# A two-lane recurrent block: the first front in another order, one lane's normalisation on VectorE

## The chip, the cores and the metric

The kernel runs on one core of a Trainium2 chip. The time is device time in microseconds (us) of one execution. Three runs of the kernel before took 686.57, 687.59 and 688.86 us, median 687.59. A fourth execution was taken with the hardware profiler: 684.94 us, of which the span from its first to its last instruction is 683.1 us.

## The reference, cut to what matters

There are 32 sequences of 256 tokens, 128 features wide. Two blocks follow each other; each multiplies an attention-like branch by a gate and adds the result to x:

```
xn = layernorm(x)
s  = L0_attn(xn);  g = silu(L0_ffn(xn));  x = x + s * g
xn = layernorm(x)
s  = L1_attn(xn);  g = silu(L1_ffn(xn));  x = x + s * g
```

In the first block, L0_attn normalises once more (gain ln_g, bias ln_b), computes a decay `sigmoid(-(xn Wx Ww + bw))`, keys k, values v and `r = sigmoid(xn Wr)`, and runs the recurrence `state = decay * state + k v^T`, `out = r . state`. L0_ffn is a mixture of 8 experts: `sigmoid(xn . router)`, the two largest kept and scaled to sum to one, and `square(relu(xn W1_e)) W2_e` of each expert weighted by them. The second block is linear attention (relu of q and k, 16 heads) with a layer norm behind it, and a feed-forward part over x and its predecessor in time.

## The kernel before

**Tiling.** 512 tokens (four tiles of 128) make a lane, two lanes make a turn, and eight turns cover the input. Every buffer exists once for each lane (`g` = 0 or 1). Each engine has its own program, written out by hand in the order in which it runs; semaphores tie them together. Nothing is scheduled by a planner: the order in the code is the order on the engine, and an instruction that waits holds up everything behind it on that engine.

**Stages of a turn.** The *front* of a turn normalises x twice: statistics on VectorE (`front_stats`, which ends in the semaphore `mv0`), two powers of -1/2 on GpSimd (`front_rstd`, L1155, semaphore `rstd0`), a bias on VectorE (`front_bias`, L932), then `xn` and `zn` on ScalarE (`front_norm`, L652 and L657). TensorE transposes both (`front_turned`, L372). ScalarE copies the transposes out (`front_first`): `xnT` feeds the router and the experts, `znT` the recurrence. TensorE then multiplies (`front_products`, L377) for decay, k and r, and for the router (`route`, L393). VectorE picks the two largest router values (`front_route`), GpSimd takes the square root of their shares (`front_root`, L1191), VectorE spreads them and turns them round into `rootT`; the SP queue stores `rootT` to a scratch array in DRAM and loads it back, broadcast to all partitions, as the experts' weights `cw_b`. Meanwhile GpSimd forms `rk` and `rd` (L1198, L1203), ScalarE places `rd` in `rF` (`front_r`, L685) and rounds `xnT` to `xnT_hi` (`front_hi`, L678), and GpSimd forms the remainder `xnT_lo` (L1208). GpSimd's `start` then makes the first totals of the decays (L1167) and grows k by one level (`grow_k`, L1179).

The *main* part alternates eight levels of the recurrence (L422, then growing k on GpSimd and r on VectorE for the next level) with the eight experts (L436 to L438, weighted on VectorE at L870, squared on ScalarE, L445). The first thing TensorE does in main is level 1, which waits for GpSimd's L1179 of `start`. The *tail* is the second block.

**Overlap.** In turn i the front of turn i+1 runs beside main and tail of turn i, and its statistics are taken a turn earlier still. Only the front of turn 0 has nothing beside it; it stands ahead of `turn(0)` in each engine's program, and GpSimd also takes the powers for turn 1 in it (`front_rstd(1)`, ahead of `start(0)`). The tail of the last turn likewise has nothing beside it.

**Matmul banks.** TensorE writes into eight banks, four names for each lane. `FILLS` lists what goes through each bank in a turn; entry n+1 may be written when entry n has been copied out.

**Waits by name.** `ready` waits for a result, `full` for a filled bank, `drained` for a bank that was copied out, `writable` for the right to write one. `early_loaded` counts the first weight load; `w1_split` counts the two halves of the split of w1, which lies in the same memory as `vw` of lane 1, so that ScalarE waits for it before `front_values`.

Of the kernel before, what the change touches and what calls it, by code (L numbers as in the profile page):

```python
# [51 lines left out]
FILLS = {  # L52
    "c0": ["xnT", "decay", "r", "vw_hi", "level0", "level2", "level4", "level6"],
    "c1": ["znT", "k", "route", "vw_lo", "diag", "level1", "level3", "level5", "level7"],
    "h": [f"h{e}" for e in range(E)] + ["y", "q", "kv_hi", "ffn_r", "ffn_v", "ctx_hi"],
# [37 lines left out]
def build(nc, x, w, out):  # L93
# [3 lines left out]
    with ExitStack() as ctx:  # L97
# [167 lines left out]
        def drains(ins, g, name):  # L265
            ins.then_inc(free[WHERE[name][0]][g], 1)
# [91 lines left out]
        def _(pe):  # L358
# [138 lines left out]
            def front_products(i):  # L497
                for g in both:
                    drained(pe, i, g, "znT")
                    product(i, g, "decay", w_decay[:], znT[g][:])  # L500
                    product(i, g, "k", WT["Wk0"][:], znT[g][:])
                for g in both:
                    product(i, g, "r", WT["Wr0"][:], znT[g][:])
                for g in both:
                    route(i, g)

# [109 lines left out]
        def _(act):  # L616
# [43 lines left out]
            def front_first(i):  # L660
                for g in both:
                    drain(i, g, "xnT", xnT[g][:], ACT.Copy)
                    drain(i, g, "znT", znT[g][:], ACT.Identity, bias=WT["ln_b"][:], scale=WT["ln_g"][:])
                for g in both:

                    drain(i, g, "decay", decay[g][:], ACT.Sigmoid, bias=neg_bw[:], scale=-1.0)
                    drain(i, g, "k", kF[g][:], ACT.Copy)
                for g in both:
                    drain(i, g, "r", r_sig[g][:], ACT.Sigmoid)
                for g in both:  # L670
                    full(act, i, g, "route")
                    drains(af(probs[g][:, :, 0:E], at("route", g)[:, 0:TILES * E].rearrange(
                        "p (j e) -> p j e", e=E), ACT.Sigmoid), g, "route")

# [79 lines left out]

            for g in both:
                front_norm(0, g)
            act.wait_ge(early_loaded, 16)
# [7 lines left out]
            front_first(0)  # L765
            front_hi(0)
            front_r(0)
            act.wait_ge(w1_split, 2)
            for g in both:
                front_values(0, g)  # L770
            act.wait_ge(loaded, 32)

# [31 lines left out]
        def _(dve):  # L804
# [255 lines left out]
            for g in both:  # L1060
                front_bias(0, g)
            for g in both:
                last = nc.vector.memset(a_diag[g][:], 0.0)
# [13 lines left out]
            front_route(0)  # L1077
            for g in both:
                front_diag(0, g)
            dve.wait_ge(loaded, 32)  # L1080
# [9 lines left out]
            front_root(0)  # L1090
            for g in both:
                front_stats(1, g)
            start_grow(0)

# [38 lines left out]
        def _(pool):  # L1133
# [8 lines left out]
            pool.wait_ge(dve_set, 1)  # L1142
            pool.wait_ge(early_loaded, 16)

# [110 lines left out]
            pool.wait_ge(w1_split, 1)  # L1255
            tt(w1_lo[:], w1, w1_hi[:].bitcast(F32), ALU.subtract).then_inc(w1_split, 1)
            front_rk(0)
            front_r(0)
            front_root(0)
            front_lo(0)  # L1260
            for g in both:
                front_rstd(1, g)
            start(0)

# [18 lines left out]
            tail_gate(TURNS - 1)  # L1283
            tail_gate1(TURNS - 1)
            for g in both:
                tail_sum(TURNS - 1, g)
            for g in both:
                tail_rstd2(TURNS - 1, g)
# [50 lines left out]
```

## Time and profile before

| | before |
|---|---|
| three runs | 686.57, 687.59, 688.86 us; median 687.59 |
| the profiled execution | 684.94 us, span 683.1 us |
| TensorE matmul busy | 624.9 us (91%) |
| weight loads busy | 545.0 us (80%) |
| VectorE busy | 556.1 us (81%) |
| ScalarE busy | 376.8 us (55%) |
| GpSimd busy | 347.8 us (51%) |
| mean granted TensorE clock | 0.967 |

PE is TensorE's matmul, PEld its weight loads, DVE VectorE, ACT ScalarE, POOL GpSimd, SP the queue that issues the DMAs. A line number such as L1155 is one of the kernel before. A matrix product in 32-bit floats stands in the trace as two instructions, so eight products of the router are sixteen rows. A row's "[a <-b]" says that the engine stood idle for a us before it, until b was done. Times on POOL are rough.

In the page's 40 slices of 17 us, TensorE is busy for nine tenths or more of every slice from 51 to 632 us; the first three slices show 3, 8 and 2 tenths, the last three 6, 9 and 0.

### The profile page before, as it was taken

The numbers are of one execution on the slowest core, as the hardware profiler recorded it, in microseconds if no ns is written. First come the engines' busy times: TensorE is split into PE (matmuls) and PEld (weight loads), VectorE is DVE, ScalarE is ACT, GpSimd is POOL, SyncE is SP. The second block draws the span as 40 slices with busy tenths as digits, with TensorE's granted clock in tenths as the row PEclk, the third lists the DMA queues.
The fourth block names the chain that finished last, engine by engine and source line by source line (L and its number), as shares of the span: only waits on it lengthen the run. The fifth ranks groups of instructions, "written<-read, shape, count | busy, mean of one in ns | idle before, by whom it ended". The sixth has DMA issues, their size and how long they took to land. (4 is left out here: it accounts for less than half of the span.)

```text
span 683.1 us, 13540 instructions
## 1 busy us (share of the span) xinstructions
PE 624.9 (91%) x4198; PEld 545.0 (80%) x4198; DVE 556.1 (81%) x1516; ACT 376.8 (55%) x774; POOL 347.8 (51%) x383
## 2 busy tenths in 40 slices
PE   3829999999999999999999999999999999999690
PEld 2628988899788988889788997889788997889670
DVE  3469659997989878997899979898889978698836
ACT  5606458367564466456583557555673675624361
POOL 4563325853566525844457536754448535465205
PEclk9959999999999999999999999999999999999895
DMA  7034111430243120440323211440313301331101
GB/s 231 7 105 122 56 32 26 133 93 17 77 126 86 37 83 14 133 109 0 92 88 99 61 47 46 125 114 9 92 45 110 93 15 47 125 89 37 32 1 31
DMA packets 47452, 49.22 MB, mean 72 GB/s; under 512 B 5952, under 2 KB 30528, under 8 KB 47296
## 3 DMA queue, kind: packets, MB, share of 16 engines
q1 hardware_dynamic: 47424, 48.89, 25.1%
q8 instruction: 13, 0.21, 0.1%
q14 instruction: 15, 0.12, 0.1%
HBM read 44.42 MB, written 4.46 MB: 72 GB/s over the span
## 5 line engine op out<-in xcount | busy, mean ns | idle before, releaser
L632 ACT ACTIVATE act_sq<-u 128x512 f32<-128x512 f32 x128 | 77.0, 626 | 165.7 <-DVE u L870 128.8
L1179 POOL TENSOR_TENSOR kF<-kF,tot 128x256 f32<-128x256 f32 x96 | 82.6, 872 | 108.3 <-PE bank_c L422 107.6
L422 PE MATMUL bank_c<-rF,kF 128*128 128x128 f32 x896 | 113.5, 280 | 16.5 <-POOL kF L1179 12.0
L445 PEld LDWEIGHTS bank_y<-late,act_sq 128*128 128x128 f32 x1024 | 124.2, 192 | 5.5
L445 PE MATMUL bank_y<-late,act_sq 128*128 128x128 f32 x1024 | 124.6, 275 | 0.0
L422 PEld LDWEIGHTS bank_c<-rF,kF 128*128 128x128 f32 x896 | 107.1, 194 | 19.2 <-issue 19.1
L870 DVE SCALAR_TENSOR_TENSOR u<-bank_h,cw_b 128x512 f32<-128x512 f32 x128 | 83.6, 683 | 20.6 <-PE bank_h L438 19.3
L861 DVE TENSOR_TENSOR rF<-rF,tot 128x512 f32<-128x512 f32 x96 | 74.2, 795 | 10.4 <-PE bank_c L422 9.9
L847 DVE COPY_PREDICATED a_diag<-late,bank_c 128x512 f32<-128x512 uint32 x80 | 71.2, 962 | 0.0
L1150 POOL TENSOR_TENSOR rs<-ve,minus_half 128x4 f32<-128x4 f32 x32 | 32.6, 1019 | 58.4 <-DVE ve L829 58.1
L436 PE MATMUL bank_h<-xnT_hi,w_hi 128*128 128x512 f32 x128 | 57.7, 451 | 0.7
L1251 POOL TENSOR_TENSOR o_out<-att,x 128x512 f32<-128x512 f32 x16 | 20.8, 1298 | 59.0 <-DVE att L1056 59.0
L438 PE MATMUL bank_h<-xnT_lo,w_hi 128*128 128x512 f32 x128 | 50.5, 395 | 0.0
L437 PE MATMUL bank_h<-xnT_hi,w_lo 128*128 128x512 f32 x128 | 50.5, 394 | 0.0
L1208 POOL TENSOR_TENSOR xnT_lo<-u,xnT_hi 128x512 fp32r<-128x512 f32 x16 | 20.1, 1276 | 47.5 <-ACT xnT_hi L678 47.5
L1191 POOL TENSOR_TENSOR share<-share,plus_half 128x8 f32<-128x8 f32 x16 | 28.1, 1772 | 16.0 <-DVE share L893 16.0
L464 PE MATMUL bank_h<-vw,a_diag 128*128 128x128 f32 x256 | 33.8, 275 | 0.0
L833 DVE TENSOR_SCALAR xn<-x,mv,rs 128x128 f32<-128x128 f32 x64 | 31.4, 554 | 1.0
L436 PEld LDWEIGHTS bank_h<-xnT_hi,w_hi 128*128 128x128 f32 x128 | 24.2, 189 | 9.6 <-DVE u L870 4.8
L384 PE MATMUL bank_c<-w_vo,act_sq 128*128 128x256 f32 x128 | 31.6, 404 | 0.0
L464 PEld LDWEIGHTS bank_h<-vw,a_diag 128*128 128x128 f32 x256 | 31.1, 192 | 0.0
L377 PE MATMUL bank_c<-act_sq,early 128*128 128x512 f32 x64 | 30.7, 602 | 0.0
(152 smaller groups left out, 1398.6 us busy)
## 6 DMA issues: line engine op xcount, KB each, us to landing
cw_b<-cw_rows SPq DMA_DIRECT2D x128, 256.0 KB, 4.2
x_in<-x SPq DMA_DIRECT2D x16, 256.0 KB, 3.1
x_res<-x SPq DMA_DIRECT2D x16, 256.0 KB, 3.0
out<-o_out SPq DMA_DIRECT2D x16, 256.0 KB, 2.3
late<-in_late SPq DMA_DIRECT2D x1, 1192.0 KB, 8.7
cw_rows<-rootT SPq DMA_DIRECT2D x64, 4.0 KB, 1.4
vw<-in_w SPq DMA_DIRECT2D x1, 512.0 KB, 6.7
early<-in_early SPq DMA_DIRECT2D x1, 456.0 KB, 6.0
```

The lines of the kernel that those rows point to most:

```text
L422: last = mm(ps[:, j * P:(j + 1) * P], kF[g][:, j * P:(j + 1) * P], q, start=True, stop=True)
L436: mm(o, w1_hi[:, cols], xnT_hi[g][:], start=True, stop=False)
L437: mm(o, w1_lo[:, cols], xnT_hi[g][:], start=False, stop=False)
L438: fills(mm(o, w1_hi[:, cols], xnT_lo[g][:], start=False, stop=True), g, name)
L445: last = mm(at("moe", g)[:, j * P:(j + 1) * P], act_sq[g][:, j * P:(j + 1) * P], w2[:, e, :], start=(e == 0 and j == 0), stop=(e == E - 1) ...
L464: last = mm(o, s, v, start=(n == 0), stop=(n == len(parts) - 1))
L632: af(act_sq[g][:], u[g][:], ACT.Square).then_inc(done["act_sq"][g], 1)
L847: ins = nc.vector.copy_predicated(o, m, ps)
L861: tt(right, right, left_tot, ALU.mult).then_inc(done["rF_level"][g], 1)
L870: drains(stt(u[g][:], at(f"h{e}", g)[:], 0.0, cw_b[n][g][:], ALU.max, ALU.mult), g, f"h{e}")
L1150: tt(rs[g][:], ve[g][:], minus_half[:, 0, :], ALU.pow).then_inc(done[name][g], 1)
L1179: tt(left, left, pairs(g, l)[:, :, 1:2].to_broadcast([P, G // (2 * half), half]), ALU.mult).then_inc(done["kF_level"][g], 1)
```

## The change

The diff touches the order of the front, mostly of turn 0, and the end of the last turn:

1. The router's product stands right behind xn's and zn's transposes on TensorE, ahead of decay, k and r, and moves from bank c1 to bank c0; ScalarE's sigmoid of it (`probs`) moves likewise. This holds for every turn.
2. In the first front, lane 1's `xn` and `zn` are computed on VectorE; ScalarE keeps lane 0.
3. GpSimd no longer waits for the first weight load ahead of its first powers.
4. In the first front ScalarE's order behind `r` becomes values, `rF`, `xnT_hi` (it was `xnT_hi`, `rF`, values).
5. In the first front GpSimd takes the root of the shares ahead of `rk` and `rd`, and the powers for turn 1 behind `start(0)`.
6. In the first front VectorE splits the biases (`bkv_*`) ahead of placing the diagonal (`front_diag`), and takes turn 1's statistics behind `start_grow(0)`.
7. At the end of the last turn GpSimd adds `ysum` ahead of multiplying `gate1`.

The diff, cut to its core:

```diff
 FILLS = {
-    "c0": ["xnT", "decay", "r", "vw_hi", "level0", "level2", "level4", "level6"],
-    "c1": ["znT", "k", "route", "vw_lo", "diag", "level1", "level3", "level5", "level7"],
+    "c0": ["xnT", "route", "decay", "r", "vw_hi", "level0", "level2", "level4", "level6"],
+    "c1": ["znT", "k", "vw_lo", "diag", "level1", "level3", "level5", "level7"],
...
             def front_products(i):
                 for g in both:
+                    route(i, g)
+                for g in both:
                     drained(pe, i, g, "znT")
...
-                for g in both:
-                    route(i, g)
...
# ScalarE, first front
-            for g in both:
-                front_norm(0, g)
+            front_norm(0, 0)
...
             front_first(0)
+            act.wait_ge(w1_split, 2)
+            for g in both:
+                front_values(0, g)
+            front_r(0)
             front_hi(0)
-            front_r(0)
-            act.wait_ge(w1_split, 2)
-            for g in both:
-                front_values(0, g)
...
# VectorE, first front
             for g in both:
                 front_bias(0, g)
+            ready(dve, 0, 1, "bias0")
+            for j in range(TILES):
+                last = ts(xn[1][:, j, :], x_in[1][:, j, :], rs_x[1][:, 0, j:j + 1], bias_x[1][:, j:j + 1],
+                          ALU.mult, ALU.add)
+            last.then_inc(done["xn"][1], 1)
+            ready(dve, 0, 1, "xn")
+            for j in range(TILES):
+                last = ts(zn[1][:, j, :], xn[1][:, j, :], rs_x[1][:, 1, j:j + 1], None, ALU.mult)
+            last.then_inc(done["zn"][1], 1)
...
             front_route(0)
-            for g in both:
-                front_diag(0, g)
...
             front_root(0)
             for g in both:
+                front_diag(0, g)
+            start_grow(0)
+            for g in both:
                 front_stats(1, g)
-            start_grow(0)
# GpSimd, first front
             pool.wait_ge(dve_set, 1)
-            pool.wait_ge(early_loaded, 16)
...
+            front_root(0)
             front_rk(0)
             front_r(0)
-            front_root(0)
             front_lo(0)
+            start(0)
             for g in both:
                 front_rstd(1, g)
-            start(0)
# GpSimd, end of the last turn
             tail_gate(TURNS - 1)
+            for g in both:
+                tail_sum(TURNS - 1, g)
             tail_gate1(TURNS - 1)
-            for g in both:
-                tail_sum(TURNS - 1, g)
             for g in both:
                 tail_rstd2(TURNS - 1, g)
```

On GpSimd, in the first front of the kernel before, the program runs (rs_x are the powers, tot and kF the first totals and the first growth of k; line numbers are those of each kernel):

```order
L1155 TENSOR_TENSOR rs_x<-ve_x,minus_half 128x8 x2
L1256 TENSOR_TENSOR w_lo<-vw,w_hi 128x1024
L1198 TENSOR_TENSOR rk<-r_sig,kF 128x512 x2
L1203 TENSOR_TENSOR rd<-r_sig,decay 128x512 x2
L1191 TENSOR_TENSOR share<-share,plus_half 128x8 x2
L1208 TENSOR_TENSOR xnT_lo<-u,xnT_hi 128x512 x2
L1155 TENSOR_TENSOR rs_x<-ve_x,minus_half 128x8 x2
L1167 TENSOR_TENSOR tot_0<-decay 128x256
L1167 TENSOR_TENSOR tot_1<-decay 128x256
L1179 TENSOR_TENSOR kF<-kF,decay 128x256 x2
```

On GpSimd, in the same place of the changed kernel:

```order
L1162 TENSOR_TENSOR rs_x<-ve_x,minus_half 128x8 x2
L1263 TENSOR_TENSOR w_lo<-vw,w_hi 128x1024
L1198 TENSOR_TENSOR share<-share,plus_half 128x8 x2
L1205 TENSOR_TENSOR rk<-r_sig,kF 128x512 x2
L1210 TENSOR_TENSOR rd<-r_sig,decay 128x512 x2
L1215 TENSOR_TENSOR xnT_lo<-u,xnT_hi 128x512 x2
L1174 TENSOR_TENSOR tot_0<-decay 128x256
L1174 TENSOR_TENSOR tot_1<-decay 128x256
L1186 TENSOR_TENSOR kF<-kF,decay 128x256 x2
L1162 TENSOR_TENSOR rs_x<-ve_x,minus_half 128x8 x2
```

The root of the shares moved up by two steps, and turn 1's powers moved behind the first growth of k.

On ScalarE, in the first front, from the sigmoid of r on (a piece of the difference; decay and kF stand ahead of it):

```order
 L625 ACTIVATE kF<-bank_c 128x512
 L625 ACTIVATE r_sig<-bank_c 128x512 x2
-L672 ACTIVATE probs<-bank_c 128x4x8 x2
+L625 ACTIVATE vw<-bank_c 128x512 x4
+L685 ACTIVATE rF<-rd 64x512 x4
 L678 ACTIVATE xnT_hi<-u 128x512 x2
-L685 ACTIVATE rF<-rd 64x512 x4
-L625 ACTIVATE vw<-bank_c 128x512 x4
 L632 ACTIVATE act_sq<-u 128x512 x4
```

The values are drained first, and `xnT_hi` comes last; `probs` went ahead of decay.

## Rows read from the trace of the kernel before

**Rows 1.** Stretches: us from:to, length, busy of PE, PEld, DVE, ACT, POOL, PEclk, DMA.

```profile
36.00:48.00 12.00, 0.23 (x2) 0.00 (x0) 8.43 (x37) 0.00 (x0) 7.06 (x8) 0.50 0.16 46
...
166.00:244.00 78.00, 76.40 (x527) 67.08 (x526) 69.32 (x188) 46.62 (x97) 42.82 (x47) 1.00 0.26 75
```

**Rows 2.** Timeline of the opening, PE: start, length, instruction, count, idle before it.

```profile
17.59 2.05 PE L377 MATMUL bank_c<-act_sq,w_decay 128*128 128x512 f32 x2 [0.80 <-ACT act_sq L625]
...
21.74 2.74 PE L377 MATMUL bank_c<-act_sq,early 128*128 128x512 f32 x6
24.32 1.85 PE L393 MATMUL bank_c<-early,u 128*128 128x8 f32 x16
...
48.21 3.52 PE L422 MATMUL bank_c<-rF,kF 128*128 128x128 f32 x16 [11.97 <-POOL kF L1179]
```

**Rows 3.** Timeline of the opening, POOL.

```profile
7.93 3.26 POOL L1155 TENSOR_TENSOR rs_x<-ve_x,minus_half 128x8 f32<-128x8 f32 x2 [3.19 <-DMA early<-in_early]
...
24.34 2.50 POOL L1198 TENSOR_TENSOR rk<-r_sig,kF 128x512 f32<-128x512 f32 x2 [4.58 <-ACT r_sig L625]
...
31.64 3.31 POOL L1191 TENSOR_TENSOR share<-share,plus_half 128x8 f32<-128x8 f32 x2 [2.34 <-DVE share L893]
34.91 2.54 POOL L1208 TENSOR_TENSOR xnT_lo<-u,xnT_hi 128x512 fp32r<-128x512 f32 x2
41.91 1.64 POOL L1155 TENSOR_TENSOR rs_x<-ve_x,minus_half 128x8 f32<-128x8 f32 x1 [4.47 <-DVE ve_x L927]
...
46.03 1.18 POOL L1167 TENSOR_TENSOR tot<-decay 128x256 f32<-128x256 f32 x2
```

**Rows 4.** Timeline of the opening, DVE.

```profile
7.89 0.17 DVE L927 TENSOR_SCALAR ve_x<-inv_x 128x4 f32<-128x4 f32 x1
...
26.95 1.13 DVE L883 SCALAR_TENSOR_TENSOR den<-top 128x4 f32<-128x4 f32 x1
...
43.17 0.17 DVE L924 TENSOR_SCALAR ve_x<-mv_x 128x4 f32<-128x4 f32 x1
...
52.46 1.39 DVE L870 SCALAR_TENSOR_TENSOR u<-bank_h,cw_b 128x512 f32<-128x512 f32 x2 [7.29 <-PE bank_h L438]
```

**Rows 5.** Timeline of the opening, ACT.

```profile
9.82 1.65 ACT L652 ACTIVATE xn<-x_in,bias_x,rs_x 128x128 f32<-128x128 f32 x4 [7.58 <-DVE bias_x L932]
11.50 1.28 ACT L657 ACTIVATE zn<-xn,rs_x 128x128 f32<-128x128 f32 x4
...
25.31 0.20 ACT L672 ACTIVATE probs<-bank_c 128x32 f32<-128x32 f32 x1 [0.19 <-PE bank_c L393]
...
28.10 2.59 ACT L685 ACTIVATE rF<-rd 64x512 f32<-64x512 f32 x4 [0.66 <-POOL rd L1203]
```

**Rows 6.** The SP queue's first expert weights, and the page's line on them.

```profile
43.32 24.22 SPq L309 DMA_DIRECT2D cw_b<-cw_rows  x16
...
cw_b<-cw_rows SPq DMA_DIRECT2D x128, 256.0 KB, 4.2
```

**Rows 7.** Waits of PE from 84 to 650 us: total us, times, longest.

```profile
PE bank_y L372 <- DVE xn L833: 8.5, 8, 5.5
```

**Rows 8.** Timeline of one steady turn, DVE and POOL.

```profile
177.07 4.31 DVE L833 TENSOR_SCALAR xn<-x,mv,rs 128x128 f32<-128x128 f32 x8
...
178.80 2.50 POOL L1198 TENSOR_TENSOR rk<-r_sig,kF 128x512 f32<-128x512 f32 x2 [0.53 <-ACT r_sig L625]
...
195.55 2.51 POOL L1208 TENSOR_TENSOR xnT_lo<-u,xnT_hi 128x512 fp32r<-128x512 f32 x2 [6.36 <-ACT xnT_hi L678]
```

**Rows 9.** Timeline of the end, POOL and ACT.

```profile
665.16 2.50 POOL L1237 TENSOR_TENSOR gate<-sig,f 128x512 f32<-128x512 f32 x2 [17.12 <-ACT sig L753]
667.61 2.54 POOL L1242 TENSOR_TENSOR ysum<-att,xn 128x512 f32<-128x512 f32 x2
670.60 1.02 POOL L1150 TENSOR_TENSOR rs<-ve,minus_half 128x4 f32<-128x4 f32 x1 [0.46 <-DVE ve L829]
...
672.13 3.19 ACT L695 ACTIVATE att<-ysum,bias_y,rs 128x128 f32<-128x128 f32 x8 [6.16 <-DVE bias_y L1046]
```

More of the change, by code:

```diff
@@ L664, in front_first @@
                 for g in both:
+                    full(act, i, g, "route")
+                    drains(af(probs[g][:, :, 0:E], at("route", g)[:, 0:TILES * E].rearrange(
+                        "p (j e) -> p j e", e=E), ACT.Sigmoid), g, "route")
+                for g in both:
                     drain(i, g, "decay", decay[g][:], ACT.Sigmoid, bias=neg_bw[:], scale=-1.0)
@@ L669, in front_first @@
                     drain(i, g, "r", r_sig[g][:], ACT.Sigmoid)
-                for g in both:
-                    full(act, i, g, "route")
-                    drains(af(probs[g][:, :, 0:E], at("route", g)[:, 0:TILES * E].rearrange(
-                        "p (j e) -> p j e", e=E), ACT.Sigmoid), g, "route")
             def front_hi(i):
@@ L765, in _ @@
             front_first(0)
-            front_hi(0)
-            front_r(0)
             act.wait_ge(w1_split, 2)
@@ L770, in _ @@
                 front_values(0, g)
+            front_r(0)
+            front_hi(0)
             act.wait_ge(loaded, 32)
@@ L1283, in _ @@
             tail_gate(TURNS - 1)
-            tail_gate1(TURNS - 1)
             for g in both:
                 tail_sum(TURNS - 1, g)
+            tail_gate1(TURNS - 1)
             for g in both:
```

## The prediction

> **What bounds the kernel now.** I read the table of stretches first. In a steady turn TensorE is busy 76.40 of 78 us and no other engine comes near; from 36 to 48 us it does 0.23 us of work [rows 1]. So two rules hold. What is taken out of the stretch ahead of the first main part comes off the time whole, because behind it TensorE works through without a break; and what is taken from any other engine in a steady turn is worth only the waits of TensorE that it ends, 1.6 us in a turn at most. The reader should then look at the end of that early gap: TensorE's level 1 at 48.21 waits 11.97 us for POOL's L1179 [rows 2]. So the opening is a chain that ends on POOL, and its timeline is the next view [rows 3]: POOL waits 4.58 us for r, 2.34 for the shares, and from the end of xnT_lo (34.91 + 2.54 = 37.45) to the first totals (46.03) it spends 8.58 us on turn 1's powers and on waiting for the statistics behind them.
>
> **The opening, step by step.** The likeliest new course, in the span's time, each time an estimate from the rows named:
>
> The first powers no longer wait 3.19 us for the first weight load [rows 3]. A power takes 3.26 / 2 = 1.63, and lane 0's moments are done before VectorE turns to lane 1, so lane 0's power ends at or before the time at which VectorE ends lane 1's statistics, 7.89 + 0.17 = 8.06 [rows 4]. Only then can VectorE make the bias: 8.2, and ScalarE starts xn at 8.3 instead of 9.82 [rows 5]: 1.5 us.
>
> ScalarE no longer does lane 1's xn and zn, 1.65 + 1.28 = 2.93 us [rows 5]. VectorE does them from 9.9 on, behind lane 1's power. The trace has no such use of VectorE; its nearest rows are eight normalising instructions in 4.31 us [rows 8], partly beside POOL, so 4.3 us is the upper end and 2.4 what I take, since POOL stands idle there (w1's split hangs on VectorE). Lane 1 is then ready at 12.4, at worst 14.2, against 15.6. The most that ScalarE's copies can move is 1.5 + 2.93 = 4.4 us; TensorE's transposes of lane 1 come in behind lane 0's, so I take 3.4. VectorE's memsets and w1's split queue behind it; who waits for them is POOL's half of the split and then ScalarE's values, which TensorE delivers only after r.
>
> The router's sixteen matmuls now stand ahead of the products: 1.85 us [rows 2], twice that at the lower clock. The first product started at 17.59; it now starts at 17.6 - 3.4 + 1.85 = 16.0, or 17.9 at the lower clock. I take 16.5 to 17. Five products at 2.74 / 3 = 0.91 us put lane 0's r at about 22, at worst 24 (now 24.3).
>
> The router's probabilities come at about 17 instead of 25.3 [rows 5]. From there VectorE needs 31.64 - 25.3 = 6.3 us to the shares now. In this it was held up: an instruction on four columns took 1.13 us beside POOL [rows 4], against 0.17 for the like elsewhere, and the second lane's probabilities came half of the router's 1.85 us later. Without POOL beside it I take 3.5 to 4.5, so the shares are there at about 20.8 and POOL's roots (3.31 us [rows 3]) end at 24.1. Then rk and rd start, 0.2 us earlier than now: the root does not gain time here, it moves into a wait of POOL's.
>
> POOL's rk and rd take 5.0 us, to 29.1. ScalarE places rd in rF, 0.65 us for each of four pieces [rows 5], so the last ends at 29.1 + 1.3 = 30.4, and only then rounds xnT: about 0.55 us for lane 0. POOL's xnT_lo starts at 31.0, having waited 1.9 us that it does not wait now, and ends at 33.5 (now 37.45). The totals follow at once, since the powers for turn 1 stand behind: 33.5 instead of 46.03, 12.5 us. Level 1 follows as before 2.2 us later, at 35.7.
>
> Bounds: if the shares come 3.5 us later (lower clock, VectorE held up again), 9 us remain; if rk starts as soon as r is there (22.5), 14 us.
>
> **What could take it back in turn 0.** The powers for turn 1 (3.26 us) now stand ahead of growing k by level 1, which waits for level 1 on TensorE, half of 3.52 us for lane 0 [rows 2]. So k comes up to 1.5 us late; the bound is 0 to 1.5 and I take 0, because between level 1 and level 2 TensorE has the experts. Turn 1's statistics on VectorE now stand behind the diagonal and rF and beside POOL's lo, totals and k. Four small instructions of a lane may each be held up a POOL instruction (the 1.13 us row); VectorE then reaches the first expert's weighting at 37 to 39.5, and TensorE delivers that at 35.7 + 52.46 - 48.21 = 40.0 [rows 4]. I take 0.3 us for it, bounds 0 to 2. The experts' weights: the first is issued at 43.32 and takes 4.2 us [rows 6], so 4.9 us ahead of its use at 52.46. The new rootT stands behind root and bias split on VectorE, beside rk and rd; if it comes at 26 to 29 the weights' issue is at 30 to 33, landed by 34.5 to 37.5, still ahead of 40.0.
>
> The Trainium skill's "SBUF — State Buffer", section "SBUF: two separate sides", says that GpSimd and certain VectorE instructions take a port pair as an exclusive lock for the whole instruction. The row of 1.13 us fits it; but a VectorE instruction inside a power of POOL's (41.91 to 43.55) took 0.17 us [rows 3, 4], so here the powers do not lock. By the rule taken whole, lane 1's last statistics would wait for lane 0's power, 0.3 us, and the sum would be 0.3 us smaller.
>
> **The steady turns.** TensorE waits for xn of the second block, 8 times, 8.5 us, of which 5.5 once at the end: 3.0 us in seven turns, 0.43 each [rows 7]. The wait comes from VectorE's eight instructions (177.07 to 181.38) that run into POOL's rk at 178.80 [rows 8]. With the router's product ahead, r comes 1.85 us later, and so rk: 180.6. VectorE is through by then, or nearly (2.4 us of work and a wait for the second power). I take 0.4 us for each of seven turns: 2.8, bounds 0 (the wait turns up again at a later step) and 3.0. The cost: rk, rd and the root end no later than now, since the root waits for the shares anyway; behind it xnT_lo waits 6.36 us for ScalarE [rows 8], which covers 1.85 three times over.
>
> **The end.** POOL's gate multiplication (2.50 us) ran while POOL waited for the attention [rows 9]. Now ysum may start a little before 667.61 [rows 9], but its second half waits for lane 1's attention, so I let it end where it ends now, at 670.15; then the gates run until 672.65. The power rs, at 670.60 now, stands behind them: 2.05 us later. ScalarE's last normalisation (672.13) follows it, and so does the rest; it followed the power's end, 671.62, by 0.5 us, of which 0.2 is the usual hand-over by VectorE's bias, and the other 0.3 go. I take +1.65 us, bounds 1.2 and 2.05. This part makes the kernel slower.
>
> **Sum.** -12.5 + 0.3 - 2.8 + 1.65 = -13.35 us against the profiled execution's 684.94 us (span 683.1): 671.6. The three runs have a median of 687.59, 2.65 above it; I predict on that: 687.6 - 13.4 = 674.2.
>
> **Rivals.**
>
> *The clock stays low in the opening.* A product took 2.05 us for two matmuls at 17.59, and 0.91 at 21.74 [rows 2]: 1.2 and then 2.4 GHz. In the new order TensorE starts 1.5 us earlier and its first work is transposes and a product of eight columns. If it rises as late as now, between 17.6 and 21.7, route takes 3.7, the shares come at 22.6, the roots end at 25.9 instead of 24.1: 1.8 us less. If it does not rise until the products are done, r comes at 17.9 + 5 x 1.82 (twice 0.91) + 0.6 = 27.6: 3.5 us less. I price it at 3: 677.2. For it speaks that all before the products, with gaps, had not brought the rise; against it that the new order has fewer gaps. The skill's "TensorE: Matmul & The Clock Gate", section "What's actually happening", says that the default is the throttled state and activity releases it; by it the new order would rise earlier, and the gap ahead of level 1, four instead of twelve us, might leave part of its 3.52 us at the higher clock, a gain of up to 1.5 us.
>
> *VectorE becomes the bound of the opening.* Root, diagonal, rF and statistics pile up behind each other beside POOL's work; if ten small instructions each wait 1.1 us, VectorE is 11 us longer on its way from the roots to the first weighting, of which its idle 7.29 us [rows 4] and some more are cover; I price it at 2.5: 676.7. The wait would show on TensorE's second expert, for VectorE.
>
> *The steady turns give nothing.* VectorE's release comes, and TensorE waits as long at level 2 or for the first weighting: 677.0.
>
> *Slower.* POOL loses 1.85 us in each turn because xnT_lo's 6.36 us of slack is not there when r is late (rF, on ScalarE ahead of xnT_hi, waits for rd), and level 1 waits for k in every turn. It outweighs the opening once a turn loses more than (12.2 - 1.65) / 7 = 1.5 us; at the full 1.85 it is 687.6 - 12.2 + 1.65 + 13.0 = 690.1. Against it: rd ends at 185.6 in the new order and ScalarE uses it only 6 us later.
>
> **How the numbers follow.** Forecast 674.2 with its own range 671 to 676: 0.62. Clock low, 677.2: 0.13. VectorE the bound, 676.7: 0.11. Steady turns nothing, 677.0: 0.08. Slower: 0.03. The rest, 0.03, gains less than 2 us for a reason not seen. The range 669.5 to 678.5 takes in, below, the opening's 14, the turns' 3.0 and the end's 1.2 (671.8) and 2.3 us for what the three runs differ by; above, the three smaller gains and 1.3 us for the same. A measurement of this kernel can tell 0.3%, 2.1 us, from no change: faster 0.94, same 0.03, slower 0.03.
>
> **What would show it.** Right: level 1 at 35 to 37 us, straight behind POOL's first growth of k; POOL's rk behind its roots, with no wait for r; TensorE without the 0.43 us for xn in each turn; rs at the end 1.9 us behind its input, POOL's gates ahead of it. Wrong: level 1 later than 39, a new wait of TensorE for VectorE behind the first expert, or a turn longer than now.

## The result and the profile after

Six runs of the changed kernel took 667.08 to 670.3 us, median 667.99; six of the kernel before beside them 685.25 to 688.86, median 686.62. The ratio is 0.9738 (95% interval 0.9721 to 0.9756): 18.6 us were gained where 13.4 were forecast, and the time lies 1.5 us under the low end of the range.

The profiled execution took 669.54 us (span 667.7, granted clock 0.976 against 0.967). It is 1.55 us above its median, and the profiled one of before 1.7 below its own; that is the difference between the 15.4 us of the spans and the 18.6 us of the medians. The spans can be split at the start of each turn's last level (L427):

| | before | after | difference | forecast |
|---|---|---|---|---|
| up to turn 0's level 7 | 81.81 | 71.61 | -10.2 | -12.2 |
| seven turns | 548.51 | 540.80 | -7.7 | -2.8 |
| from there to the end | 52.78 | 55.29 | +2.5 | +1.65 |

The seven turns take 77.85, 77.97, **79.69**, 77.99, 77.99, **79.49** and 77.53 us before, and 77.32, 77.32, 77.33, 77.34, 77.33, 77.16 and 77.0 after: each is shorter by 0.5 to 0.7 us, and two long ones are gone.

The stretches after, in the columns of [rows 1]; the third is one turn:

```profile
24.00:36.00 12.00, 8.59 (x50) 7.27 (x48) 6.50 (x20) 7.06 (x12) 8.93 (x8) 0.83 0.41 134
36.00:42.00 6.00, 4.86 (x20) 4.60 (x21) 2.77 (x14) 0.00 (x0) 6.00 (x7) 0.50 0.24 91
...
248.00:325.30 77.30, 76.18 (x526) 67.04 (x525) 68.97 (x189) 46.33 (x97) 42.59 (x47) 1.00 0.26 75
```

TensorE's work in a turn is what it was; the gap of twelve us ahead of level 1 has become one of four. TensorE's timeline of the opening, which answers to [rows 2]:

```profile
13.77 3.42 PE L393 MATMUL bank_c<-early,u 128*128 128x8 f32 x16
17.04 2.05 PE L377 MATMUL bank_c<-act_sq,w_decay 128*128 128x512 f32 x2
...
22.00 2.74 PE L377 MATMUL bank_c<-act_sq,early 128*128 128x512 f32 x6
24.58 3.62 PE L384 MATMUL bank_c<-w_vo,act_sq 128*128 128x256 f32 x16
...
37.14 3.75 PE L422 MATMUL bank_c<-rF,kF 128*128 128x128 f32 x16 [4.17 <-issue]
```

The router's product comes 10.5 us earlier but takes 3.42 us instead of 1.85: by the durations TensorE works at the lower of its two clock levels (1.2 instead of 2.4 GHz) until about 21 us, although the clock column still reads 1.00 there. Level 1 starts at 37.14 instead of 48.21. GpSimd (to [rows 3]), VectorE (to [rows 4]) and ScalarE (to [rows 5]):

```profile
6.07 1.65 POOL L1162 TENSOR_TENSOR rs_x<-ve_x,minus_half 128x8 f32<-128x8 f32 x1 [1.33 <-DVE ve_x L926]
...
20.57 3.30 POOL L1198 TENSOR_TENSOR share<-share,plus_half 128x8 f32<-128x8 f32 x2 [3.40 <-DVE share L892]
24.60 2.50 POOL L1205 TENSOR_TENSOR rk<-r_sig,kF 128x512 f32<-128x512 f32 x2 [0.73 <-ACT r_sig L625]
...
32.03 2.97 POOL L1215 TENSOR_TENSOR xnT_lo<-u,xnT_hi 128x512 fp32r<-128x512 f32 x2 [2.48 <-ACT xnT_hi L678]
34.97 1.18 POOL L1174 TENSOR_TENSOR tot<-decay 128x256 f32<-128x256 f32 x2
```

```profile
9.99 1.11 DVE L1063 TENSOR_SCALAR xn<-x_in,rs_x,bias_x 128x128 f32<-128x128 f32 x4
11.14 0.87 DVE L1068 TENSOR_SCALAR zn<-xn,rs_x 128x128 f32<-128x128 f32 x4
...
18.37 0.17 DVE L882 SCALAR_TENSOR_TENSOR den<-top 128x4 f32<-128x4 f32 x1
...
42.21 1.44 DVE L869 SCALAR_TENSOR_TENSOR u<-bank_h,cw_b 128x512 f32<-128x512 f32 x2 [3.13 <-PE bank_h L438]
```

```profile
28.73 2.57 ACT L685 ACTIVATE rF<-rd 64x512 f32<-64x512 f32 x4
31.33 1.15 ACT L678 ACTIVATE xnT_hi<-u 128x512 fp32r<-128x512 f32 x2
```

GpSimd's totals follow xnT_lo at once. VectorE normalises lane 1 in 2.0 us, chooses the two largest without the 1.13 us instruction of before, and waits for TensorE at the first weighting: it does not bind. In this execution the late link is ScalarE: `rF` starts at 28.73, behind the values, though GpSimd's rd had its first half at about 28.3, and `xnT_hi` comes behind all of rF. The experts' weights (to [rows 6]) are issued from 28.40 on:

```profile
28.40 29.70 SPq L309 DMA_DIRECT2D cw_b<-cw_rows  x16
```

The steady turn (to [rows 8]): VectorE's second normalisation is through before GpSimd starts rk. TensorE's transposes of it (L372) then run without a break, and of the eight waits in [rows 7] only the one of 5.5 us in the last tail is left.

```profile
166.33 2.35 DVE L832 TENSOR_SCALAR xn<-x,mv,rs 128x128 f32<-128x128 f32 x8
...
169.85 2.50 POOL L1205 TENSOR_TENSOR rk<-r_sig,kF 128x512 f32<-128x512 f32 x2 [2.32 <-ACT r_sig L625]
```

```profile
PE bank_y L372 <- DVE xn L832: 5.5, 1, 5.5
```

The end (to [rows 9]):

```profile
651.81 1.26 POOL L1249 TENSOR_TENSOR ysum<-att,xn 128x512 f32<-128x512 f32 x1 [0.31 <-DVE att L1033]
653.03 2.49 POOL L1244 TENSOR_TENSOR gate<-sig,f 128x512 f32<-128x512 f32 x2
655.49 1.99 POOL L1157 TENSOR_TENSOR rs<-ve,minus_half 128x4 f32<-128x4 f32 x2
...
656.73 3.19 ACT L695 ACTIVATE att<-ysum,bias_y,rs 128x128 f32<-128x128 f32 x8 [7.83 <-DVE bias_y L1045]
```

From the gate's first input (sig, 664.45 before, 647.37 after) to the end it is 18.65 us before and 20.33 after. The other 0.83 us of the +2.5 lie ahead of it, behind TensorE's wait of 5.45 us: the next product, four instructions at L549, took 3.62 us instead of 2.85, and what follows it 1.20 instead of 0.68.

### The profile page after: what moved, and what is told of

Same layout as the page of the kernel before. It is cut to its first block and busy times, and to the rows that moved or that the text cites. A ratio compares the mean times of both kernels' runs of the same rounds, so it can differ in the third digit from the quotient of the medians.

```text
span 667.7 us, 13541 instructions
## 1 busy us (share of the span) xinstructions
PE 623.3 (93%) x4198; PEld 545.7 (82%) x4198; DVE 553.4 (83%) x1524; ACT 373.1 (56%) x766; POOL 346.1 (52%) x383
## 5 line engine op out<-in xcount | busy, mean ns | idle before, releaser
L1258 POOL TENSOR_TENSOR o_out<-att,x 128x512 f32<-128x512 f32 x16 | 20.8, 1299 | 59.2 <-DVE att L1055 59.2
L436 PEld LDWEIGHTS bank_h<-xnT_hi,w_hi 128*128 128x128 f32 x128 | 24.5, 191 | 9.7 <-DVE u L869 4.8
L1249 POOL TENSOR_TENSOR ysum<-att,xn 128x512 f32<-128x512 f32 x16 | 20.3, 1289 | 20.4 <-DVE att L1033 20.4
L695 ACT ACTIVATE att<-ysum,bias_y,rs 128x128 f32<-128x128 f32 x64 | 26.2, 482 | 8.4 <-DVE bias_y L1045 7.8
L384 PE MATMUL bank_c<-w_vo,act_sq 128*128 128x256 f32 x128 | 28.9, 379 | 0.0
```

What stands on the lines that cost most here:

```text
L384: last = mm(at(name, g)[:, m * step:m * step + n], tokT[:, j * P:(j + 1) * P], weight, start=True, stop=True)
L436: mm(o, w1_hi[:, cols], xnT_hi[g][:], start=True, stop=False)
```

## Where the long turns come from

In the kernel before, TensorE's order in a turn is products, router, transposes of the second block, values. An ordinary turn of before, and one of the changed kernel:

```profile
180.32 0.63 PE L372 MATMUL bank_y<-early,xn 128*128 128x128 f32 x4
181.43 0.65 PE L372 MATMUL bank_y<-early,xn 128*128 128x128 f32 x4 [0.48 <-DVE xn L833]
181.92 3.62 PE L384 MATMUL bank_c<-w_vo,act_sq 128*128 128x256 f32 x16
```

```profile
169.67 1.04 PE L372 MATMUL bank_y<-early,xn 128*128 128x128 f32 x8
170.54 3.62 PE L384 MATMUL bank_c<-w_vo,act_sq 128*128 128x256 f32 x16
```

A long turn of before, clock by stretches (same columns) and TensorE's rows:

```profile
256.00:258.00 2.00, 2.00 (x16) 1.60 (x14) 1.87 (x4) 1.32 (x3) 1.47 (x3) 1.00 0.34 100
258.00:260.00 2.00, 1.52 (x12) 1.29 (x13) 1.97 (x11) 0.80 (x2) 2.00 (x3) 0.89 0.00 0
260.00:262.00 2.00, 2.00 (x7) 1.63 (x7) 1.85 (x5) 1.55 (x3) 1.72 (x2) 0.50 0.00 0
262.00:264.00 2.00, 2.00 (x9) 1.68 (x8) 1.93 (x24) 2.00 (x5) 0.38 (x1) 0.76 0.00 0
```

```profile
259.40 1.01 PE L372 MATMUL bank_y<-early,xn 128*128 128x128 f32 x4 [0.48 <-DVE xn L833]
260.20 4.98 PE L384 MATMUL bank_c<-w_vo,act_sq 128*128 128x256 f32 x16
```

Behind the wait of 0.48 us the granted clock fell from 1.00 to 0.50, that is from 2.4 to 1.2 GHz, for some three us, and the values took 4.98 us instead of the ordinary turn's 3.62. It happened in two of the seven turns of this execution. So the wait may cost twice: 0.65 us in every turn, and 1.6 more in some. The experiments test this first.

## The experiments

Each kernel was timed beside the kernel before; all ratios are to it. A thousandth is 0.69 us.

| kernel | median, us | ratio (95% interval) |
|---|---|---|
| changed kernel | 667.99 | 0.9738 (0.9721 to 0.9756) |
| 1 route first alone | 680.93 | 0.9927 (0.9914 to 0.9940) |
| 2 rk late | 678.77 | 0.9896 (0.9881 to 0.9910) |
| 3 route last in after | 681.28 | 0.9927 (0.9905 to 0.9948) |
| 4 tail back | 665.49 | 0.9715 (0.9693 to 0.9737) |
| 5 powers back | 673.32 | 0.9784 (0.9752 to 0.9817) |
| 6 lane 1 on ScalarE | 670.54 | 0.9768 (0.9739 to 0.9797) |
| 7 early xnT_hi | 666.79 | 0.9714 (0.9685 to 0.9743) |
| 8 early xnT_hi, old end | 663.32 | 0.9668 (0.9641 to 0.9694) |
| 9 early wait back | 669.49 | 0.9778 (0.9747 to 0.9808) |
| 10 warm | 667.72 | 0.9746 (0.9714 to 0.9777) |
| 11 warm, early xnT_hi, old end | 665.30 | 0.9697 (0.9676 to 0.9719) |

**1. The kernel before with the router first, and nothing else.**

```diff
-    "c0": ["xnT", "decay", "r", "vw_hi", ...
-    "c1": ["znT", "k", "route", "vw_lo", ...
+    "c0": ["xnT", "route", "decay", "r", "vw_hi", ...
+    "c1": ["znT", "k", "vw_lo", ...
# TensorE: route(i, g) ahead of front_products; ScalarE: probs ahead of decay
```

> The kernel before with only the router's product moved ahead of decay, k and r (banks and ScalarE's sigmoid with it). Theory A (order of the steady turns): each turn 77.3 us as after instead of 77.97, 4.5 us over seven, and no turn of 79.5 us (a fall of TensorE's clock behind router, transposes and the wait for xn), 3.3 us in the profiled run of before; against that the opening of before becomes some 3 us longer, since r comes 3 us later there and the values, diagonal and statistics behind it. Sum -5 us: 681.6, all steady turns within 0.1 us of each other. Theory B (the falls of the clock are chance): turns of 77.3 us but one or two of them 1.6 us longer, as before; 684.9.

The seven turns took 540.9 us, none above 77.4, with no wait for xn. The opening alone was 2.2 us longer (level 7 at 84.0 instead of 81.81). Theory A's 681.6 us was met by 680.93, and the turns' whole gain, 7.6 us between the two profiles, comes from this edit.

**2. The kernel before, GpSimd held until the router's probabilities are out.** TensorE's order stays as it was.

```diff
# GpSimd, front_rk
-    drained(pool, i, g, "k")
+    drained(pool, i, g, "route")
```

> The kernel before with one wait changed: GpSimd's rk waits until the router's bank is drained (before: k's), so in steady turns it starts 1.2 us later and VectorE's xn of the second block runs free of it; TensorE's order is that of before. Theory A1 (the wait for xn is what lengthens the turn, and the idle time it brings is what lets the clock fall): 77.3 us in every turn, no fall: -7 us, 679.5. Theory A2 (the wait lengthens the turn, but the clock falls because the router's eight columns stand next to the transposes): 77.3 us, one or two turns 1.6 us longer: -4 us, 682.5. Theory C (the wait is replaced by another): 686.5, turns of 77.97.

```profile
177.38 2.36 DVE L833 TENSOR_SCALAR xn<-x,mv,rs 128x128 f32<-128x128 f32 x8
...
180.28 2.50 POOL L1198 TENSOR_TENSOR rk<-r_sig,kF 128x512 f32<-128x512 f32 x2 [1.69 <-ACT probs L672]
```

VectorE's eight instructions take 2.36 us instead of 4.31 [rows 8], the waits for xn are gone, and the turns take 540.6 us, none above 77.33; the time is theory A1's (679.5 expected). So it is the wait that lengthens every turn and goes with the fall of the clock, not the place of the router's product; and the wait came from rk running beside VectorE. This one changed wait brings 7.1 us by the ratios, the steady turns' part of the change without its other edits.

**3. The changed kernel with the router last again.**

```diff
# FILLS, TensorE and ScalarE of experiment 1 taken back; the rest of the change stays
```

> The changed kernel with the router's product put back behind r (banks and sigmoid with it). Theory A: turns of 77.97 us and one or two of 79.5, +4.5 and +3.3, and in the opening GpSimd's roots, now ahead of rk, wait for a late router: rk at 30 instead of 24.6, +5: 668.0 + 12.8 = 681. Theory B (falls of the clock are chance, as likely in both): +9.5, 677.5. If the early router gave the opening nothing: +8, 676.

The turns took 79.52, 78.0, 77.97, 79.63, 77.96, 77.82 and 79.22 us, 550.1 together: waits for xn 8.5 us in 8 times, and three long turns. One of them:

```profile
96.25 1.05 PE L372 MATMUL bank_y<-early,xn 128*128 128x128 f32 x4 [0.31 <-DVE xn L832]
97.10 4.95 PE L384 MATMUL bank_c<-w_vo,act_sq 128*128 128x256 f32 x16
```

By the time theory A again (681), though its parts are off both ways: the turns cost 9.3 us (7.8 expected, for one or two long turns), the opening 3.0 us (5 expected). The effect of the turns goes with the wait in 1 and 2, and comes back with it in 3. The opening's end is level 7 at 74.64: behind the router, moved late, stand the shares, the roots, rk and rd.

**4. The changed kernel with the gates ahead of ysum at the end.**

```diff
             tail_gate(TURNS - 1)
+            tail_gate1(TURNS - 1)
             for g in both:
                 tail_sum(TURNS - 1, g)
-            tail_gate1(TURNS - 1)
```

> The changed kernel with the end of the last turn as before (gate1 ahead of ysum on GpSimd). Theory A: the power rs comes 1.7 us earlier and all behind it: 668.0 - 1.7 = 666.3. Rival: the order of the two is hidden behind VectorE's statistics, no change, 668.0.

From sig to the end it took 18.6 us, as before. By the ratios it is 1.6 us faster than the changed kernel, intervals overlapping; by the rows of the end 1.7, as theory A has it. In this execution, with the same opening, TensorE's clock rose earlier; the router's product took 2.20 us, values started at 20.85 instead of 24.58 and level 1 at 35.01 instead of 37.14.

```profile
20.85 3.62 PE L384 MATMUL bank_c<-w_vo,act_sq 128*128 128x256 f32 x16
...
35.01 3.54 PE L422 MATMUL bank_c<-rF,kF 128*128 128x128 f32 x16 [3.77 <-POOL kF L1186]
```

**5. Turn 1's statistics and powers where they were.**

```diff
# VectorE
+            for g in both:
+                front_stats(1, g)
             for g in both:
                 front_diag(0, g)
             start_grow(0)
-            for g in both:
-                front_stats(1, g)
# GpSimd
-            start(0)
             for g in both:
                 front_rstd(1, g)
+            start(0)
```

> The changed kernel with one part undone: turn 1's statistics stand again ahead of the diagonal on VectorE, and its two powers again ahead of the first totals on GpSimd. Theory A (what GpSimd does ahead of the first totals comes off the time at its own length, and VectorE's statistics end in the shade of rk, rd and xnT_lo): the two powers, 3.2 us, stand in the way again and nothing else; level 1 at about 40.4 us instead of 37.1, time 671.2. Rival B (the whole 8.6 us that the kernel before spent between xnT_lo and the totals came from this part, statistics included): level 1 at 45.7, time 676.6. Rival C (hidden, because turn 0 has cover behind level 1, and k for level 1 no longer stands behind the powers): 668.0. Turns of 77.3 us and no fall of TensorE's clock in them by every theory.

```profile
32.26 2.94 POOL L1215 TENSOR_TENSOR xnT_lo<-u,xnT_hi 128x512 fp32r<-128x512 f32 x2 [2.48 <-ACT xnT_hi L678]
35.16 3.68 POOL L1162 TENSOR_TENSOR rs_x<-ve_x,minus_half 128x8 f32<-128x8 f32 x2
38.82 1.18 POOL L1174 TENSOR_TENSOR tot<-decay 128x256 f32<-128x256 f32 x2
```

Theory A: the powers stand in the way with their own 3.68 us and no wait; level 1 came at 40.99 (40.4 expected), and by the ratios it is 3.2 us slower, intervals overlapping a little. The rest of the 8.6 us of [rows 3], the wait for the statistics, is not due to this edit: VectorE took them from 24.5 to 30.6, while GpSimd was at rk and rd, because the root had gone ahead.

**6. Lane 1's xn and zn on ScalarE.** The two VectorE loops go, and ScalarE calls `front_norm(0, g)` for both lanes.

> The changed kernel with one part undone: lane 1's xn and zn of the first front on ScalarE again. Theory A: lane 1's transposes come 2.0 to 2.9 us later, so do the router's product and the products behind it, and the root and rk with them; part of it comes back, since TensorE's products then run at the higher clock: level 1 1.5 to 2.5 us later than 37.1, time 670.0. Rival B: the wait of GpSimd's xnT_lo for xnT_hi (2.48 us), which stands behind the values and rF, covers it: 668.0. Rival C (VectorE's normalising brought the whole gain that stands ahead of GpSimd's rk, 3 us or more): 671.5.

By the ratios 2.1 us slower, as theory A has it, though the intervals overlap. Its one profile shows the router's product 1.25 us later and level 1 only 0.7 (37.84); there the clock rose one product earlier. That VectorE's normalising helps is likely but not shown clear of the noise, and its size is open.

**7. xnT_hi right behind the probabilities, xnT_lo ahead of the roots.**

```diff
# ScalarE, first front: front_hi(0) behind probs, inside front_first
# GpSimd
+            front_lo(0)
             front_root(0)
             front_rk(0)
             front_r(0)
-            front_lo(0)
             start(0)
```

> The changed kernel with one part carried further: in the first front ScalarE rounds xnT_hi right behind the router's probabilities, and GpSimd forms xnT_lo ahead of its roots, in the time in which it waits for the shares. Theory A (xnT_lo stands on the chain only because ScalarE's rF, and with it xnT_hi, come behind the values): the wait of 2.48 us goes whole, and what xnT_lo itself takes (2.97 us) goes as far as GpSimd's wait of 3.40 us for the shares covers it: level 1 3 to 5 us earlier than 37.1, time 664.0. Rival B (GpSimd beside VectorE slows the router's choice of the two largest, so that the shares, the roots and rk come 2 us later): 666.5. Rival C (the opening is bound elsewhere, by VectorE's way to the first expert's weighting): 668.0.

```profile
17.01 2.50 POOL L1216 TENSOR_TENSOR xnT_lo<-u,xnT_hi 128x512 fp32r<-128x512 f32 x2
```

```profile
17.05 1.26 DVE L884 COPY pick<-top 128x8 f32<-128x8 f32 x1
```

```profile
29.89 6.48 PE L422 MATMUL bank_c<-rF,kF 128*128 128x128 f32 x32 [1.53 <-ACT rF L687]
...
40.01 0.50 PE L436 MATMUL bank_h<-xnT_hi,w_hi 128*128 128x512 f32 x1 [2.24 <-DVE u L870]
```

Level 1 now follows level 0 without a break: theory A's part happened. Rival B's did too: beside xnT_lo, two copies of 128x8 on VectorE took 1.26 and 1.24 us, against 0.17 in the changed kernel, so that rk started at 24.62, no earlier than there, although the values came 3.7 us earlier. And TensorE then waits 2.24 us for VectorE's first weighting, which stands behind turn 1's statistics; level 2 came at 44.87 instead of 46.66. That is rival C's bound. What is left is 1.7 us against the changed kernel by the ratios, intervals overlapping. The profiles do not bear it out at the same clock: experiment 4's execution, with the changed kernel's opening and values at 20.85 (here 20.87), has rk at 22.42, level 2 at 43.70 and level 7 at 68.67; here they come at 24.62, 44.87 and 69.78, although level 1 (about 33.2) is 1.8 us ahead. So rival B's 2 us and rival C's bound ate the gain in this execution.

**8. The same with the old end.**

> The early xnT_hi and xnT_lo of the run before this one, and at the end the gates ahead of ysum as in the kernel before. If the two gains add (they lie 600 us apart): 2.5 us below the run with the early xnT_hi alone, 661.5. Rival (the end's gain is smaller than its timeline says, or the two executions differ by the clock of the opening): 663 to 664.

663.32 us, ratio 0.9668 (0.9641 to 0.9694): faster than both kernels, 4.8 us under the changed one by the ratios, intervals apart. How the 4.8 us divide is open. The time is the rival's (663 to 664); the additive 661.5 was reckoned from 664, and the run before this one took 666.79. From that run it is 3.2 us by the ratios, intervals overlapping, but between the two profiles only 1.24 us lie at the end and 2.5 in the opening (level 7 at 67.25 instead of 69.78), whose code is the same. Against experiment 4, which differs by the early xnT_hi alone, it is 3.2 us by the ratios, intervals just meeting.

**9. GpSimd's wait for the first weight load back** (`pool.wait_ge(early_loaded, 16)` ahead of the first powers).

> The changed kernel with one part undone: GpSimd waits again for the first weight load ahead of its first powers. Theory A (the first powers start the opening's chain): they start at about 7.4 to 7.7 us instead of 5.8, lane 0's xn 1.5 us later; lane 1's, which VectorE makes behind lane 0's power and the second one, up to 1.5 us later; level 1 at about 38.6 instead of 37.1, time 669.5. Rival B: the transposes wait for the same load through TensorE's own first products (0.59 us is what the transposes of lane 0 wait for xn in the changed kernel), and xnT_lo's wait of 2.48 us covers the rest: 668.0.

The first powers started at 7.78 and lane 0's transposes at 11.36 instead of 9.84: the 1.5 us of the sum, to a tenth. In this execution the clock rose at about 15 us, and level 1 came ahead of the changed kernel's 37.14; against experiment 4's 35.01, where the clock rose about as early, it is 1.3 us late:

```profile
36.34 3.75 PE L422 MATMUL bank_c<-rF,kF 128*128 128x128 f32 x16 [3.82 <-POOL kF L1187]
```

By the ratios 2.7 us slower, intervals overlapping. Theory A is the likelier; how much of the 1.5 us reaches the time is not shown.

**10. Work for TensorE ahead of the opening.**

```diff
# TensorE, ahead of its first products; gate1 is set to zero by VectorE
+            for n in range(3):
+                mm(bank["c1"][0][:], gate1[0][:, 0, :], gate1[0][:].rearrange("p j n -> p (j n)"), ...)
```

> The changed kernel with three more products of 512 columns on TensorE, over a buffer of zeros, ahead of its first weight products, in the time in which it waits for their load (1.5 to 7 us); their result is overwritten, nothing else changes. It prices the clock of the opening by itself. In the changed kernel's own profile the router's product took 3.42 us and the first three products 2.05, 1.92 and 1.58, against 1.85 and 1.02 at the higher level. Theory A (the lower clock up to 22 us is what the opening term was short of, and work ahead of the opening brings the higher level there): transposes in 0.6 instead of 1.1 us, the router's product in 1.85, values at about 20 instead of 24.58, level 1 at 33.5 to 35.0 instead of 37.1, time 665.5, and the runs differ by less. Rival B (the clock does not rise, or has fallen again by the time of the transposes): 668.0. Rival C (the clock rises but the way over VectorE's choice of the two largest and GpSimd's roots doesn't get shorter): level 1 at 36.5, 667.4.

```profile
1.53 5.11 PE L364 MATMUL bank_c<-gate 128*128 128x512 f32 x6 [1.53 <-DVE gate L812]
...
13.27 1.85 PE L398 MATMUL bank_c<-early,u 128*128 128x8 f32 x16
...
20.21 3.62 PE L389 MATMUL bank_c<-w_vo,act_sq 128*128 128x256 f32 x16
...
34.90 3.75 PE L427 MATMUL bank_c<-rF,kF 128*128 128x128 f32 x16 [3.56 <-POOL kF L1192]
```

In this execution the router's product ran at the higher level, the values came 4.4 us earlier, but level 1 only 2.2, since GpSimd's roots end later than r is there (rival C's reason). Without the extra products experiment 4's execution had level 1 at 35.01 too. The runs show no gain at all, as rival B's time has it.

**11. The same ahead of the kernel of experiment 8.**

> The kernel with the early xnT_hi and xnT_lo and the old end, with the three products over zeros of the run before this one added. If what the clock gives adds to the early xnT_lo: 661.5. If VectorE's way from the roots to the first expert's weighting (it binds with the early xnT_lo: TensorE waited 2.25 us for it) takes the gain: 663.3, no change.

Neither expectation: 665.3 us, by the ratios 2.0 slower than without, intervals overlapping.

```profile
8.00:12.00 4.00, 2.45 (x13) 1.74 (x13) 2.21 (x12) 3.60 (x13) 1.64 (x1) 0.68 1.00 366
12.00:14.00 2.00, 2.00 (x12) 2.00 (x11) 1.68 (x4) 1.86 (x3) 0.00 (x0) 0.50 1.02 297
...
20.00:22.00 2.00, 2.00 (x4) 0.95 (x3) 1.85 (x17) 0.61 (x2) 0.70 (x1) 0.50 0.00 0
```

The clock had fallen to 0.50 by the time of the transposes, and rose only behind 22 us: router's product 3.42 us, values at 25.36. The three early products do not decide when the clock rises; what does is open.

## Why the prediction was wrong

**The steady turns: the step that failed.** "I take 0.4 us for each of seven turns: 2.8, bounds 0 and 3.0" took the matmul's wait in [rows 7] for the whole cost. It measured 7.7 (540.8 against 548.5), over twice the upper bound; with it the sum would have been 669.3. Two things were missing. First, the wait also breaks the flow of the transposes: before, those of lane 1 start 1.11 us behind lane 0's and the values 0.49 behind them (180.32, 181.43, 181.92), after, from the first transpose to the values it is 0.87 instead of 1.60 us (169.67, 170.54), 0.73 us, of which 0.65 reach the turn. Seven times 0.65 is 4.6. Second, the clock fell behind the wait in two of seven turns, 1.7 and 1.5 us. This stood in the trace of before, in turns of 79.69 and 79.49 us among others of 77.9, but the prediction read one turn, and an ordinary one, and argued for all seven from it. Its rule that a steady turn can give back 1.6 us at most fails there too: the long turns became 2.4 and 2.3 us shorter, because a product at the lower clock counts as busy. The mechanism (VectorE runs into rk; router first moves rk away) was right, as experiments 1 to 3 show. So the rival that the steady turns give nothing did not come.

**The opening** went by the mechanism forecast and gave 2.0 us less in the profiled execution. Level 1 came 1.4 us late: rk waited 0.73 us for r and started at 24.60 (24.1 in the sum), rF ended at 31.30 (30.4), xnT_lo took 2.97 us (2.5). From level 1 to level 2 it is 9.52 us, before 8.63, since the first expert's products ran at the lower clock; the sum had 0.3 there, for VectorE. The forecast of level 1 at 35.7 lies between two executions of this same opening, 37.14 and 35.01; which it is goes with TensorE's clock. That was the first rival, and its case (3 us less) happened in part. The opposite hope, an earlier rise and part of level 1 at the higher clock, did not come: level 1 took 3.75 us, before 3.52. The terms: powers without the wait 1.5 us (experiment 9: 1.5 at the transposes), VectorE's eight instructions 2.4 us (2.0), powers behind the totals 3.3 us (experiment 5: 3.7 to 3.9), xnT_lo's new wait 1.9 us (2.5). VectorE's way from the first probabilities to the shares, forecast at 3.5 to 4.5 us, took 5.05 (15.52 to 20.57), 3.35 of them behind the second lane's, which the slow product brought 1.7 us after the first; the first came 1.5 us earlier than reckoned, so that the shares at 20.57 met the forecast's 20.8 by luck. What the sum had not seen is that rF stands behind the values, which in turn follow TensorE's clock; with the clock up (experiment 4) rF waits 1.06 us for GpSimd's rd, as the sum has it.

**VectorE as the bound** did not come: it waits 3.13 us for the first expert. Experiment 7 shows how near the rival was: with level 1 4 us earlier, it binds. The prediction's ground for powers that do not lock out VectorE, the row at 43.17, reads one buffer only; the changed kernel has the better row, an instruction with two inputs that took 0.16 us at 38.71, inside the power from 37.70 to 39.33.

**The end** was right in its mechanism: forecast +1.65, +1.68 from sig on, and experiment 4 gives it back. The +2.5 up to the last instruction has 0.8 us of the clock behind the wait of 5.45.

**The slower rival** did not come: xnT_lo's slack in a steady turn is 5.96 us of the 6.36 [rows 8], where 1.85 less were reckoned with.

**The base.** The forecast took the gain in one profiled execution off the median of three. Of the 6.2 us by which it missed, only 2.05 are the terms: 4.9 too little for the turns, against 2.0 too much for the opening and 0.85 too little for the end's cost, which offset each other by luck. The other 4.2 are the base: the profiled execution of before lay 2.65 us under its median of three, that of after 1.55 above its median of six. The range had allowed 2.3 for this, but with no allowance for the turns beyond 3.0.

## What to carry to other kernels

A busy share counts work at the lower clock as busy. Before pricing a short wait of TensorE in a loop, list the period of every turn: turns that are longer than the others show what else the wait does, and a mean wait of 0.43 us was worth 1.1 us a turn here. A step that goes off the chain takes what stands behind it along only as far as the next late link, so name that link (here rF and xnT_hi, behind the values on ScalarE), and before moving it ahead look what runs beside its new place. Reordering one place for another's sake (ysum ahead of the gates here) is tested alone: of seven edits this one cost 1.7 us by its rows.

## What the runs showed of the hardware

A wait of 0.31 to 0.48 us of TensorE, behind a product of eight columns and transposes, was followed in two or three turns of seven (the kernel before, experiment 3) by a fall of the granted clock from 1.00 to 0.50 for some three us, in a kernel whose TensorE is busy 91% of the span; in the profiles of the eleven kernels without that wait none of 77 turns showed it. Why the other nine turns with the wait kept the clock is open. In the opening the rise came at 12 to 15 us in some executions and at 20 to 23 in others, by the durations of the products, even with the same opening (the changed kernel and experiment 4), and 5 us of products ahead of it did not settle it. The Trainium skill's "TensorE: Matmul & The Clock Gate", section "What's actually happening", says that throttled is the default and that activity releases it. Experiment 11 agrees in part: behind 5 us of products the next ones ran at the higher clock (two of L367 in 0.49 us, 0.80 in the changed kernel), but after a wait of 1.20 and one of 1.35 us the clock stood at 0.50 from 12 to 22 us, with TensorE busy throughout.

VectorE's eight normalising instructions took 4.31 us beside GpSimd's product of 128x512 and 2.36 without it (experiment 2), its 128x8 copy 1.26 us beside one and 0.17 without (experiment 7).
